# One first transfer, regrouped hyperbolic sums, and probabilities scaled on GpSimd in a two-layer decoder

**Profiler page.** The page is one execution under the profiler, slowest core; times in us unless marked ns, Lnnn a source line. Parts: engine busy times, 40 slices in busy tenths (PEclk is TensorE's granted clock), DMA queues, the critical chain, the costliest instruction groups (busy, mean ns, idle before and its releaser), DMA issues.

```text
span 146.1 us, 2813 instructions; the slowest of 8 cores (142.7 to 146.1 us)
## 1 busy us (share of the span) xinstructions
PE 121.7 (83%) x1063; PEld 89.6 (61%) x1068; DVE 95.4 (65%) x319; ACT 71.2 (49%) x218; POOL 20.6 (14%) x40
## 2 busy tenths in 40 slices
PE   6279789997989998999495988969979887997880
PEld 2043358874766797988272525446968685895860
DVE  2353996689924648938886889795379975432512
ACT  3021487427965698336003115458379998402010
POOL 2193000110001100002351330001010002020101
PEclk9968999999999999999959599999999999999998
DMA  4899999940000000000000000000000000000000
GB/s 110 177 272 220 424 304 298 302 123 7 0 0 0 4 0 0 4 0 0 0 2 0 0 4 0 0 0 0 4 0 2 0 7 0 0 4 0 7 11 18
DMA packets 3261, 8.43 MB, mean 58 GB/s; under 512 B 592, under 2 KB 2000, under 8 KB 2896
## 3 DMA queue, kind: packets, MB, share of 16 engines
q1 hardware_dynamic: 2960, 7.73, 18.3%
q10 hardware_dynamic: 288, 0.52, 1.6%
HBM read 7.73 MB, written 0.13 MB: 54 GB/s over the span
## 4 chain that ended last, share of the span: by engine, by line
PE 44%; ACT 21%; DVE 19%; issue 7%; DMA 4%; POOL 2%; POOLq 0%; SPq 0%; DVEq 0%; ACTq 0%
ACT big L431 6%; PE banks L1074 5%; DMA x_in<-x_dram 4%; PE banks L931 4%; DVE big L625 3%; PE banks L941 3%; DVE top L624 3%; PE banks L1134 3%; PE banks L1161 3%; PE banks L1093 3%; ACT big L403 2%; PE banks L1098 2%; PE banks L957 2%; PE banks L910 2%; PE banks L993 2%
## 5 line engine op out<-in xcount | busy, mean ns | idle before, releaser
L314 POOL TENSOR_TENSOR rstd<-variance,powers 128x1 f32<-128x1 f32 x14 | 7.8, 558 | 92.3 <-DVE variance L582 90.0
L403 ACT ACTIVATE big<-banks 128x512 f32<-128x512 f32 (+1 forms) x24 | 13.5, 603 | 4.4 <-PE banks L941 4.2
L941 PE MATMUL banks<-const,big 128*128 128x128 f32 (+1 forms) x96 | 13.7, 278 | 1.1 <-ACT big L396 0.7
L624 DVE TENSOR_REDUCE top<-banks 128x4 f32<-128x512 f32 (+1 forms) x18 | 12.1, 672 | 3.6 <-PE banks L931 3.6
L941 PEld LDWEIGHTS banks<-const,big 128*128 128x128 f32 (+1 forms) x96 | 10.4, 140 | 5.2 <-ACT big L396 2.2
L625 DVE TENSOR_TENSOR big<-banks,top 128x512 f32<-128x512 f32 (+1 forms) x18 | 12.2, 680 | 0.6
L431 ACT ACTIVATE big<-banks,top 128x120 f32<-128x120 f32 x32 | 11.4, 438 | 1.5 <-DVE top L786 1.5
L1074 PE MATMUL banks<-big,weights 128*128 128x256 f32 x32 | 9.3, 443 | 0.0
L879 PE MATMUL banks<-zeros 128*128 128x512 bf16 x24 | 7.3, 408 | 2.2 <-DVE small L753 1.3
L1161 PE MATMUL banks<-big,weights 128*128 128x128 f32 x64 | 8.3, 282 | 0.8 <-DVE big L817 0.8
L431 ACT ACTIVATION_READ_ACCUMULATOR big<-banks,top 128x1 f32 x32 | 8.9, 285 | 0.0
(11 more groups left out here) (219 smaller groups left out, 272.2 us busy)
## 6 DMA issues: line engine op xcount, KB each, us to landing
weights<-weights_dram SPq DMA_DIRECT2D x1, 1801.0 KB, 13.4
weights<-weights_dram SPq DMA_DIRECT2D x1, 1410.0 KB, 22.3
weights<-weights_dram SPq DMA_DIRECT2D x2, 512.0 KB, 17.0
weights<-weights_dram SPq DMA_DIRECT2D x1, 768.0 KB, 10.5
const<-c_dram SPq DMA_DIRECT2D x1, 512.0 KB, 15.5
weights<-weights_dram SPq DMA_DIRECT2D x1, 449.5 KB, 8.0
row_parts<-dense_part_ SPq DMA_DIRECT2D x3, 128.2 KB, 20.6
weights<-weights_dram SPq DMA_DIRECT2D x1, 259.0 KB, 15.7
```

The source lines that it names most:

```text
L403: act.activation(probs[s][0:keys, 4 * T * g:4 * T * g + 4 * T], b[s][g][0:keys, :], ACT.Exp, scale=scale)\
L624: link(dve.tensor_reduce(largest, sc, AX.X, ALU.max))
L941: last = pe.transpose(b[s][g][0:keys, T * j:T * j + T], shifted[s][:, at:at + keys], ident)
```

**Starting point.**

| | before |
|---|---|
| time, median of 3 runs | 147.43 us (146.75 to 147.52) |
| profiled execution: its own time | 147.86 us |
| profiled execution: span of its slowest core (core 6) | 146.1 us (the cores: 142.7 to 146.1) |
| busy of that span: TensorE, VectorE, ScalarE, GpSimd | 121.7, 95.4, 71.2, 20.6 us |
| chain that ended last, by engine | TensorE 44%, ScalarE 21%, VectorE 19%, issue 7%, DMA 4%, GpSimd 2% |
| mean granted TensorE clock, cores | 0.961 to 1.000 |

**Reference program.**

```python
x = x + L0_attn(layernorm(x))            # causal, 16 heads of 8, slopes by distance
x = x + L0_xattn(layernorm(x), ctx)      # 120 context rows of 96, then a two-layer relu net
x = x + L0_ffn(layernorm(x))             # hyperbolic experts, below
x = x + L1_attn(layernorm(x))            # causal, gated, scores / 0.1
x = x + L1_xattn(layernorm(x), ctx)      # 16 heads of 64: softmax(q k^T / 8) v
x = x + L1_ffn(layernorm(x))             # one of 4 experts, gelu, layernorm

def _time(space):
    return sqrt(clip(sum(space * space, -1) + 1, 1e-6))
def _llinear(x, W, b):
    s = x @ W.T + b
    return concatenate([_time(s), s])
def _lresnet(x, y, w):
    z = x + w * y
    inner = -z[..., :1] ** 2 + sum(z[..., 1:] ** 2, -1)
    return z / sqrt(clip(-inner, 1e-6))
# L0_ffn: y = (1, 0, ..., 0); for the two chosen experts in order: y = _lresnet(y, expert(x), weight);
#         then y = _lresnet(y, shared(x), 1.0)
```

**Change tried.** Both inputs, the identity and the head mask arrive in one transfer (`first`); the context of both slots in one; all loads are issued by SyncE, the first weights second and the rows sixth. Constant 1 in the time column of the biases makes the sums of squares contain the 1 that was added before. The hyperbolic sums are regrouped, with terms of the weights formed earlier. The masks of score banks 2 and 3 become steps of their own. GpSimd scales the last attention's probabilities. The order strings are new.

```diff
+FIRST = [("x0", D), ("x1", D), ("ident", 128), ("head", 4)]
...
-            load(0, x_loaded, x_in, x)
-            load(1, x_loaded, x_in, x)
-            load_const(0, K32, c32, "ident", "head", fcol)
-            load_const(1, K16, c16, "ident", "slope_k", ccol)
+            sp.dma_start(first[:, :], x).then_inc(first_loaded, 16)
+            sp.dma_start(W[0][:, :], wts[0]).then_inc(w_loaded[0], 16)
+            load_const(0, K16, c16, "ident", "slope_k", ccol)
             sp.dma_start(W[1][:, :], wts[1]).then_inc(w_loaded[1], 16)
-            for n in range(SLOTS):
-                load(n, ctx_loaded, ctx_in, ctx)
+            sp.dma_start(ctx_both[:, :], ctx).then_inc(ctx_loaded, 16)
+            sp.dma_start(raw[:, :], rows).then_inc(rows_loaded, 16)
...
+                def share(g):
+                    pool.wait_ge(ev["inverse3"][s], nth(n, "inverse3", g))
+                    heads = probs[s][:, 4 * C * g:4 * C * g + 4 * C].rearrange("p (c t) -> p c t", c=4)
+                    inv = inverse[s][:, 4 * g:4 * g + 4]
+                    pool.tensor_tensor(heads, heads, inv.unsqueeze(2).to_broadcast([128, 4, C]), ALU.mult)\
+                        .then_inc(ev["share3"][s], 1)
...
-            act.dma_start(W[0][:, :], wts[0]).then_inc(w_loaded[0], 16)
-            act.dma_start(raw[:, :], rows).then_inc(rows_loaded, 16)
...
-                    dve.tensor_scalar(sm[s][:, 34:35], sm[s][:, 27:28], sm[s][:, 27:28], 1.0, ALU.mult, ALU.add)
-                    link(dve.tensor_scalar(sm[s][:, 35:36], sm[s][:, 27:28], 2.0, None, ALU.mult))
+                    weight_terms()
...
-                    link(square_of(1))
-                    dve.tensor_scalar(sm[s][:, 12:15], sm[s][:, 6:9], 1.0, None, ALU.add).then_inc(ev["otime_in"][s], 1)
+                    square_of(1).then_inc(ev["otime_in"][s], 1)
...
+                def weight_terms():
+                    dve.tensor_scalar(w1_twice, w1, 2.0, None, ALU.mult)
+                    dve.tensor_scalar(w2_twice, w2, 2.0, None, ALU.mult)
+                    dve.tensor_scalar(one_w1w1, w1, w1, 1.0, ALU.mult, ALU.add)
+                    link(dve.tensor_scalar(one_w2w2, w2, w2, 1.0, ALU.mult, ALU.add))
 
                 def length_one():
                     dve.wait_ge(ev["otime"][s], nth(n, "otime"))
-                    link(dve.tensor_scalar(sm[s][:, 45:46], t1, 2.0, w1, ALU.mult, ALU.add))
-                    dve.tensor_scalar(sm[s][:, 28:29], sm[s][:, 45:46], w1, 1.0, ALU.mult, ALU.add)\
+                    dve.tensor_scalar(sm[s][:, 34:35], t1, w1_twice, one_w1w1, ALU.mult, ALU.add)\
                         .then_inc(ev["inner"][s], 1)
-                    link(dve.tensor_scalar(p12, t1, t2, sm[s][:, 36:37], ALU.mult, ALU.subtract))
-                    link(dve.tensor_scalar(c2, p12, w1, t2, ALU.mult, ALU.add))
-                    dve.tensor_scalar(c2, c2, w2_twice, 0.0, ALU.mult, ALU.max)
-                    link(dve.scalar_tensor_tensor(sm[s][:, 40:42], sm[s][:, 9:11], t3, sm[s][:, 37:39],
+                    dve.tensor_scalar(p23, t2, t3, sm[s][:, 38:39], ALU.mult, ALU.subtract)
+                    link(dve.scalar_tensor_tensor(sm[s][:, 39:41], sm[s][:, 10:12], t1, sm[s][:, 36:38],
                                                   ALU.mult, ALU.subtract))
-                    dve.tensor_scalar(c3, p13, w1, t3, ALU.mult, ALU.add)
-                    dve.tensor_scalar(q23, p23, w2, None, ALU.mult)
+                    dve.scalar_tensor_tensor(q23, p23, 0.0, w2_twice, ALU.max, ALU.mult)
+                    link(dve.scalar_tensor_tensor(sm[s][:, 42:44], sm[s][:, 39:41], w1, sm[s][:, 10:12],
+                                                  ALU.mult, ALU.add))
+                    dve.scalar_tensor_tensor(sm[s][:, 42:44], sm[s][:, 42:44], 0.0, sm[s][:, 45:47], ALU.max, ALU.mult)
                     link(dve.tensor_copy(oe[s].rearrange("p (j d) -> p j d", j=3)[:, :, 0], sm[s][:, 9:12]))
...
-                def share(g):
+                def invert(g):
                     dve.wait_ge(ev["probs3"][s], nth(n, "probs3", g))
-                    inv = inverse[s][:, 4 * g:4 * g + 4]
-                    link(dve.reciprocal(inv, rsum[s][:, 4 * g:4 * g + 4]))
-                    heads = probs[s][:, 4 * C * g:4 * C * g + 4 * C].rearrange("p (c t) -> p c t", c=4)
-                    dve.tensor_tensor(heads, heads, inv.unsqueeze(2).to_broadcast([128, 4, C]), ALU.mult)\
-                        .then_inc(ev["share3"][s], 1)
+                    dve.reciprocal(inverse[s][:, 4 * g:4 * g + 4], rsum[s][:, 4 * g:4 * g + 4])\
+                        .then_inc(ev["inverse3"][s], 1)
...
+                def mask_third(a):
+                    pe.wait_ge(ev[f"q{a}"][s], nth(n, f"q{a}"))
+                    pe.wait_ge(ev[f"v{a}"][s], nth(n, f"v{a}"))
+                    mask_scores(2)
+
+                def mask_last(a):
+                    pe.wait_ge(ev[f"kx{a}"][s], nth(n, f"kx{a}"))
+                    mask_scores(3)
...
-                    if a != 1:
-                        mask_scores(2, 3)
```

More of the change, by code:

```diff
@@ L57 @@
 CTX_ROWS = 112
-CONST32 = [("ident", 128), ("head", 4), ("iota", NE), ("iota_up", NE), ("origin", D), ("pair", 96)]
+FIRST = [("x0", D), ("x1", D), ("ident", 128), ("head", 4)]
+CONST32 = [("iota", NE), ("iota_up", NE), ("origin", D), ("pair", 96)]
 def columns(table):
@@ L80 @@
 SIGNALS = {
[L81 removed]
+    "pool": ["rstd0", "rstd1", "rstd2", "time", "otime", "rescale", "rescale", "rescale", "rstd4", "rstd5", *4 * ("share3",), "rstd6", "base", "rstd7"],
     "act": ["xT0", *attention(0, "q", "v", *HEADS_DONE["act"]), "v1", "oT0", "lks", "lks",
@@ L90 @@
             "inner", "inner", "inner", "var4", "xn4", "kx2", "key_gate", *attention(2, *HEADS_DONE["dve"], "onorm"),
-            "var5", "xn5", *attention(3, "topped", "topped", "share", "topped", "share", "topped", "turned", "share", "turned", "share"), "var6", "xn6", "fchosen", "fT", "var7", "out_ready"],
+            "var5", "xn5", *attention(3, "topped", "topped", "inverse", "topped", "inverse", "topped", "inverse", "turned", "inverse", "turned"), "var6", "xn6", "fchosen", "fT", "var7", "out_ready"],
     "pe": ["xflip0", "qkv0", *attention(0, *HEADS_DONE["pe"], "oflip"), "kv1", "oflip0", "y0", "lk", "lk",
@@ L111, in nth @@
     return n // SLOTS * len(names) + at + 1
-KEEP_WARM = {"start": (7, 8), "x0.proj": (1, 0), "step0": (3, 5), "step1": (1, 5), "step2": (1, 2), "x4": (1, 3),
-             "x5": (0, 1), "x6": (0, 0), "f.flip": (0, 1), "f.out": (1, 4)}
+KEEP_WARM = {'start': (7, 8), 'x0.proj': (1, 0), 'step0': (3, 5), 'step1': (1, 5), 'step2': (1, 2), 'x4': (1, 3), 'x5': (0, 1), 'x6': (0, 0), 'f.flip': (0, 1), 'f.out': (1, 4)}
 ORDER = {
[L121 to L127, removed]
+    "pool": "0101010000010111110100001111011001",
+    "act": "010011000000101111001100011011110000001011110110110001011001010110101000111010010011000001101111"
+           "10100101001011000101010110111011",
+    "dve": "010101000011110000011110100011110100011010010101101010110000010001011100111010011011101000111100"
+           "000000110011111111000001111010001111",
+    "pe": "001101000011101000001101010110001011010111101000001101101101010101010110100100110110110000101110"
+           "000100010001111010011110000110100111010110011101010100010010011100010101101011011111",
 }
@@ L152, in decoder @@
     fcol, n32 = columns(CONST32)
+    acol, nfirst = columns(FIRST)
     with ExitStack() as stack:
@@ L167, in decoder @@
         dve_order = semaphores("dve_order", SLOTS)
-        x_loaded, ctx_loaded = (semaphores(name, SLOTS) for name in ("x_loaded", "ctx_loaded"))
+        first_loaded, ctx_loaded = (stack.enter_context(nc.semaphore(name)) for name in ("first_loaded", "ctx_loaded"))
         out_stored = stack.enter_context(nc.semaphore("out_stored"))
         w_loaded = semaphores("w_loaded", 6)
-        const_loaded = semaphores("const_loaded", 5)
+        const_loaded = semaphores("const_loaded", 4)
         wide_kv_loaded = stack.enter_context(nc.semaphore("wide_kv_loaded"))
@@ L196, in k16, with k32 @@
             return K16[:, ccol[name]]
-        def k32(name, p=128):
-            return K32[0:p, fcol[name]]
+        def k32(name):
+            return first[:, acol[name]] if name in acol else K32[:, fcol[name]]
         def row(name):
             return part[:, rcol[name]]
-        x_in = per_slot("x_in", [128, D])
-        ctx_in = per_slot("ctx_in", [CTX_ROWS, C])
+        first = sb("first", [128, nfirst])
+        x_in = [first[:, acol[f"x{s}"]] for s in range(SLOTS)]
+        ctx_both = sb("ctx_in", [CTX_ROWS, B * C])
+        ctx_in = [ctx_both[:, C * s:C * s + C] for s in range(SLOTS)]
         res = per_slot("res", [128, D])
@@ L231, in decoder @@
         junk = per_slot("junk", [128, D])
+        crossed = per_slot("crossed", [128, 3 * D])
         big = per_slot("big", [128, 4 * 1024])
@@ L314, in rsqrt, with time @@
```

(64 more changed lines are left out.)

20 lines of the change are left out of this document (7 added, 13 removed).

**Estimate beforehand.** The prediction took a chain through all engines as the bound, where only shorter handovers count. Gains of 1.8 + 0.9 + 0.4 - 0.2 = 2.9 us off 147.43 gave 144.5 us, range 142.3 to 146.7.

**After the run.** Run time went down by 2.6%.

The changed kernel takes 143.45 us (143.22 to 143.65, four runs) against 147.19 us for the kernel before in the same comparison: a ratio of 0.9736, 95% interval 0.9706 to 0.9766, 3.7 us faster between the medians. The forecast was 144.5 us, with a range of 142.3 to 146.7. The profiled execution took 143.65 us, with a span of 141.6 us on its slowest core, core 1. Two executions that ran in a slower state of the chip (159.21 us of the kernel before, 147.56 us of one variant) are left out of the comparisons.

A forecast was written before the change was run, and what follows sets the result against it.

The forecast's parts named there:

- The start: Head of the chain: inputs and identity in one first transfer, landing near 4.3 us; counted as 1.8 us gained.
- The sums: Hyperbolic sums: no added 1, one operation for the first length, shorter remaining run; 0.9 us gained in all.
- The masks: Masks written before the last operand is ready; perhaps 0.4 us gained.
- The last attention: ScalarE's exponentials on the chain, so relieving VectorE brings little; GpSimd scaling delays each by 0.45 us; 0.2 us lost.
- The way to the other side: Eight serial GpSimd scalings delay transposes 2 to 3 us, queued weights eat the start's gain: 148.5 us; slower 0.08.

**Why the forecast of about 3 us faster came out at 3.7.**

**The main cause.** Two parts of the change make the whole gain. The regrouped sums, put alone into the kernel before, brought it from 147.4 to 145.2 us; the one first transfer on top of them brought 143.7 us, and the full change takes 143.5. The scaling on GpSimd, the split masks and the new orders give and take nearly equal amounts: on the median core slot 0 of the hyperbolic stage is 0.76 us shorter with them and the third attention 0.13, the last attention 0.97 us longer and the end 0.07. On three of the eight cores, two of them the slowest, the third attention is 0.8 us longer instead, where the granted clock fell to 0.50 around 75 us. With the new order it falls there on all eight cores, as it does with two moves of that order alone in the kernel before; with the sums alone it falls on two.

**The start: counted at 1.8 us, measured 1.2 to 1.5.** The forecast was that both inputs would land near 4.3 us instead of 6.56 us for the second. The transfer landed 3.1 us after its issue and the first normalisation ran at 5.33 us instead of 7.17. The mechanism, an earlier landing at the head of the chain, was right. The size was that of the one core in the profile, where slot 1's statistics began last, at 6.56 us; on the others they began at 4.67 to 6.41. Over the 8 cores they came only 0.6 us earlier (median). But on four cores TensorE had stood for the identity, which came in a transfer of its own, and that wait went too: slot 1's first transposition came 1.19 us earlier, the statistics before the hyperbolic layer 1.24 us (medians). With the old loads put back into the changed kernel all of this was lost (145.2 us). The longest of these waits, core 0 of the kernel before:

```profile
7.28 0.47 PE L873 MATMUL banks<-const,xn 128*128 128x128 f32 x1 [2.79 <-DMA const<-c_dram]
```

**The sums: counted at 0.9 us, measured 2.2: the step that failed.** The terms for one slot were right: 0.2 for the added 1, 0.25 for the first length and 0.4 for the rest make 0.85; the run from the first length to the copy behind it went from 1.84 to 1.18 us, and slot 0 gained 0.78. But the forecast let the second slot's share vanish, because GpSimd and VectorE would overlap it with other work. VectorE takes both slots' small operations in one fixed order and they are on the chain in both, so with the sums alone the stage became 0.78 us shorter in slot 0 and another 1.03 in slot 1, on every core. On five of the eight cores a second gain came with it. TensorE's filler multiplies wait for these sums, and slot 1's expert outputs stood behind the fillers. TensorE had stood idle for 1.04 and 0.80 us; then the granted clock fell to 0.50 (1.2 GHz), and the eight multiplies took 3.40 us (core 2). With the shorter sums the clock stayed at 1.00 there and they took 1.89, on all eight cores; slot 1 gained 2.3 to 2.5 us there instead of 1.03. Moving the multiplies ahead of the fillers without the shorter sums gained nothing (147.6 us): the low clock then fell into the next attention, which became 0.57 us longer. Cores 3 and 4 of the kernel before stood as long and kept full clock for these multiplies, so the wait is not the whole cause; what decides between the cores is not shown. The forecast had no term for the clock.

**The masks: counted at 0.4 us, no gain shown.** With the old loads put back the first layers took as long as before (46.44 and 46.41 us, medians that vary by up to 1.2 us between executions). On the cores whose first multiplies were fast, the way from slot 1's first transposition to the statistics before the hyperbolic layer took 37.66 and 38.17 us in the changed kernel, 38.13 to 38.53 with the sums and loads alone, so a few tenths are possible. The masks were never tried by themselves, here or in the third attention; no run shows this term.

**The last attention: counted at a loss of 0.2 us; the changed stage is 0.97 us longer.** The reason given, that ScalarE's exponentials are on the chain and a lighter VectorE brings little, held in the order before: GpSimd's scaling alone made that kernel 1.1% slower, with 0.8 us lost in this stage. In the changed order it does not hold. There, with the scaling put back on VectorE, VectorE took the chain over and the stage grew by another 2.1 us (145.4 us). So the scaling was needed by the new order rather than a gain. GpSimd's scaling took 0.99 us, not 1.1. The Trainium skill (GPSIMD Engine Reference, Engine selection) has GpSimd about twice as slow as VectorE on elementwise work with two inputs; here it was 0.99 against 0.66 us, 1.5 times, and the measurement decides. Which step of the new order lengthened this stage is not settled: moving slot 1's normalisation behind slot 0's first exponentials, the one attempt, made it 1.5 us longer still.

**The way to the other side**, eight scalings in series that delay the transposes by 2 to 3 us, did not come: in the changed order the scalings fit between ScalarE's exponentials. The errors of the forecast partly cancelled: 1.3 us too little for the sums and nothing for the 0.9 us that the new order gave ahead of the last attention, against 0.3 to 0.6 too much at the start, 0.4 for the masks there, and 0.8 lost in the last attention beyond the 0.2 allowed. That 144.5 us came within 1.1 us of the measured time is in part luck.

**What to carry to other kernels.**

A run of small dependent operations costs its full length in every slot that passes it, if an engine with a fixed order carries both; count it once per slot before you call any of it overlapped. Look at what waits for that run: a TensorE that stands for it can fall to half clock and pay a second time in the multiplies behind (3.40 us instead of 1.89 here). Look at every core for this: the median of eight hid a fall that cost three cores of the changed kernel, the slowest among them, 0.9 us. When parts of a change come with new orders, put the parts alone into the old order as well, since undoing them in the new one may also measure how well the order was fitted to them (the sums, the loads and the scaling, each undone by itself, cost about 1.9, 1.7 and 1.9 us, and the whole change gained 3.7).

**What the runs showed of the hardware.**

VectorE's normalisation of 128x128 took 1.00 us instead of 0.35 where GpSimd scaled probabilities at the same time (kernel before with the scaling on GpSimd, core 2; GpSimd's line, then VectorE's, and VectorE's of the other slot without GpSimd beside it):

```profile
121.36 0.99 POOL L331 TENSOR_TENSOR big<-big,inverse 128x480 f32<-128x480 f32 x1
121.43 1.00 DVE L596 TENSOR_SCALAR xn<-res,mean_var,rstd 128x128 f32<-128x128 f32 x1 [0.58 <-POOL rstd L314]
```

```profile
105.43 0.35 DVE L596 TENSOR_SCALAR xn<-res,mean_var,rstd 128x128 f32<-128x128 f32 x1
```

It began 0.07 us after GpSimd's scaling and ended 0.08 after it; on all eight cores it took 1.00 us. The Trainium skill (SBUF — State Buffer, Who interferes with whom) says that such an operation, when it runs in a fast two-port mode, and a GpSimd operation exclude each other, the later one waiting for the whole instruction; the row is in line with that, though no run shows which mode it ran in. VectorE's maxima and copies beside the same scalings kept their 0.63 to 0.69 us. So work given to GpSimd can cost VectorE time even where neither waits for the other's data, and it depends on the operation.
